# Two buffers for each copied partial sum, fewer waits, and ScalarE for the third copy, in a Strassen-form MoE and MLP stack

## The chip, the core and the metric

The kernel runs on one core of one Trainium2 chip. The core's engines run on their own and meet only at semaphores: TensorE (PE) for matmuls, with its weight loads shown apart (PEld), VectorE (DVE), ScalarE (ACT), GpSimd (POOL) and SyncE (SP, which here only starts DMA transfers). The metric is the device time of one execution in microseconds.

## The reference, cut to what matters

```
x = x + (x @ W_base.T + b_base + 2 * lora(x, cond_8))            # two samples of 1024 x 256
x = x + (x @ (sum_g cond_8[g] * weight[g] * mask).T + bias)
x = x + moe(x)      # shared gated MLP + the two best of 8 experts, 256 -> 1024 -> 256 each:
                    #   out += we * (gelu_tanh(x @ gate_w) * (x @ up_w)) @ down_w
x = x + l3(x)       # one expert per sample, 256 -> 512 -> 256:
                    #   (silu(x @ Wu.T + bu) * (x @ Wg.T + bg)) @ Wd.T + bd
```

All is fp32. The kernel gets near that accuracy from a faster matmul format by splitting each operand in a rounded part (`_hi`) and the rest (`_lo`) and making three matmuls of each product: hi·hi, lo·hi, hi·lo.

## The kernel before, in words

The first 30 us make the first two layers, whose weights are small. What follows, nearly all of the time, is the main loop over 28 blocks (`NSB`): 12 blocks for the MoE of sample 0, 12 for sample 1, then 2 and 2 for the last layer. `FIRST = [0, 12, 24, 26]` holds the first block of each of these four groups. A block makes 256 hidden units for 1024 tokens, as a 2 x 2 tiling (2 unit tiles, 2 token chunks of 512) of gate and of up.

Each such 2 x 2 tile product is made by Strassen's scheme in Winograd's form, with seven products instead of eight. `j = 2n` is gate and `j = 2n + 1` is up of block n. Per j the seven are `m1` to `m7`, 3 matmuls of 512 columns each (lines 726, 730, 734). Partial sums are shared through four PSUM banks: `m1` goes to `a_ps`; ScalarE's `seed` (line 517) copies it to `b_ps[j % 2]`, on which `m6`, `m7` and `m4` then pile up; between these the bank is copied out at two points, `copy_u2` after `m6` (ScalarE, line 525) and `copy_u3` after `m7` (VectorE, line 975). `m2` finishes tile 0 in `a_ps`. `m5` and `m3` pile up in `e_ps`, and VectorE adds the two copies to it: `add_c22` (line 982) after `m5`, `add_c12` (line 990) after `m3`. For gate the sums go to `g_f`, for up they stay in `u_f`.

The tiles then pass ScalarE's `nonlinear` (gate, lines 542 and 546), VectorE's `gate(n, i)` (gate times up, lines 1012 and 1017), ScalarE's `high_h` (line 553) and VectorE's `low_h` (line 1024), which split the hidden tile, and `down(n, i)` on TensorE (lines 794 and 798, 6 matmuls). A tile is called by its place i in the order (0, 2, 1, 3).

The work of every engine is written out in a fixed order, and every engine runs its list strictly in that order. On TensorE one block is, for j = 2n and again for 2n + 1: `m6(j), m2(j), down(n-1, ..), m7(j), m5(j), m1(j+1), down(n-1, ..), m4(j), m3(j)`: 66 matmuls of 512 columns.

`u_f` has one buffer for the u2 copy and one for the u3 copy. So `copy_u2(2n)` waits until `gate(n-1, 3)` has read the last up tile (line 524), `copy_u2(2n+1)` waits for `add_c12(2n)` (line 522), and `copy_u3` waits in the same way (lines 971 to 974). `m7(j)` waits for `copy_u2(j)` and `m4(j)` for `copy_u3(j)`.

Beside this, for the weights of block n + 1, GpSimd forms the four combined blocks (`combine`) and all `_lo` parts of weights (`low_a1, low_a22, low_s, low_dn`), and ScalarE the `_hi` parts (`high_a1, high_a22, high_s, high_dn`). At a new group the combined token operands T1 to T4 are made by `combine_t`, `high_t` and `low_t`; in the MoE they are spread over five blocks, for the last group (26) they are made within block 25.

## Time and profile before

| | us |
|---|---|
| median of 3 runs | 538.12 (537.77 to 538.73) |
| profiled execution | 534.21 |
| its span, first to last instruction | 532.4 |
| TensorE busy (modelled ends) | 479.5 |
| VectorE busy | 388.1 |
| ScalarE busy | 291.2 |
| GpSimd busy | 295.9 |

A profile is one execution. Its rows give the start and the length of each instruction and, in square brackets, how long its engine stood idle before it and what released it. A matmul's end is modelled: two neighbours overlap in the rows, so its length isn't its price; the distance between two starts is.

### The profile page before, as it was taken

What the parts mean: (1) busy time and instruction counts of PE and PEld (TensorE: products, weight loads), DVE (VectorE), ACT (ScalarE), POOL (GpSimd) and SP (SyncE); (2) the same over time, 40 slices, a digit from 0 to 9 for tenths busy, and PEclk for the clock granted to TensorE, in tenths of its full rate; (3) what the DMA queues carried; (4) which work ended last, traced back from release to release, by engine and by line L of the source; (5) the groups of instructions that cost most, each with busy time, mean ns of one, the idle gap of its engine ahead of it and who ended that gap; (6) DMA issues with size and microseconds to landing.
All of it is one profiled execution on the core that took longest, in us unless ns stands there. A gap on an engine that the chain in (4) does not pass through costs nothing. (4 is left out here: it accounts for less than half of the span.)

```text
span 532.4 us, 6906 instructions
## 1 busy us (share of the span) xinstructions
PE 479.5 (90%) x2056; PEld 376.7 (71%) x2056; DVE 388.1 (73%) x522; ACT 291.2 (55%) x566; POOL 295.9 (56%) x293
## 2 busy tenths in 40 slices
PE   5988999888998999999898889989999998978986
PEld 4866678666777777777677667777777776766764
DVE  2986767787877667566777878776677776877866
ACT  5446455656466554665446564665546645565452
POOL 0338457465755757556575656557575574467500
PEclk9999999999999999999999999999999999988999
DMA  7920030065560301103012030030300000000024
GB/s 168 357 89 2 0 105 15 0 162 78 90 149 0 120 1 60 59 1 119 0 55 65 2 118 0 1 119 2 118 0 2 1 0 1 1 1 1 1 41 119
DMA packets 58645, 29.57 MB, mean 56 GB/s; under 512 B 40560, under 2 KB 52464, under 8 KB 58608
## 3 DMA queue, kind: packets, MB, share of 16 engines
q1 hardware_dynamic: 58608, 29.13, 20.5%
q8 instruction: 17, 0.28, 0.2%
q14 instruction: 20, 0.16, 0.1%
HBM read 27.02 MB, written 2.10 MB: 55 GB/s over the span
## 5 line engine op out<-in xcount | busy, mean ns | idle before, releaser
L726 PE MATMUL bank<-t_hi,gu_hi 128*128 128x512 f32 x392 | 160.5, 409 | 39.6 <-ACT u_f L525 33.9
L1024 DVE TENSOR_TENSOR h_lo<-g_f,h_hi 128x512 fp32r<-128x512 f32 x112 | 93.3, 833 | 88.7 <-ACT h_hi L553 88.6
L734 PE MATMUL bank<-t_lo,gu_hi 128*128 128x512 f32 x392 | 156.0, 398 | 1.6 <-DVE t_lo L966 1.6
L730 PE MATMUL bank<-t_hi,gu_lo 128*128 128x512 f32 x392 | 155.8, 398 | 0.0
L403 POOL TENSOR_TENSOR gu_lo<-s_f,gu_hi 128x512 fp32r<-128x512 f32 x56 | 83.9, 1498 | 84.1 <-ACT gu_hi L504 84.1
L726 PEld LDWEIGHTS bank<-t_hi,gu_hi 128*128 128x128 f32 x392 | 74.0, 189 | 72.6 <-ACT u_f L525 49.4
L525 ACT ACTIVATE u_f<-bank 128x512 f32<-128x512 f32 x56 | 33.4, 597 | 128.0 <-DVE g_f L1012 74.5
L392 POOL TENSOR_TENSOR gu_lo<-raw_gu,gu_hi 128x256 fp32r<-128x256 f32 x56 | 46.7, 835 | 83.8 <-ACT gu_hi L491 83.8
L553 ACT ACTIVATE h_hi<-g_f 128x512 fp32r<-128x512 f32 x112 | 67.7, 631 | 46.7 <-DVE g_f L1012 36.4
L734 PEld LDWEIGHTS bank<-t_lo,gu_hi 128*128 128x128 f32 x392 | 74.1, 189 | 20.4 <-DVE t_lo L966 2.4
L794 PE MATMUL bank<-h_hi,dn_hi 128*128 128x512 f32 x224 | 88.6, 395 | 0.0
L794 PE MATMUL bank<-h_hi,dn_lo 128*128 128x512 f32 x224 | 88.2, 394 | 0.0
L730 PEld LDWEIGHTS bank<-t_hi,gu_lo 128*128 128x128 f32 x392 | 74.2, 189 | 15.4
L798 PE MATMUL bank<-h_lo,dn_hi 128*128 128x512 f32 x224 | 69.6, 392 | 0.5 <-DVE h_lo L1024 0.5
L1012 DVE SCALAR_TENSOR_TENSOR g_f<-g_f,w_pass,u_f 128x512 f32<-128x512 f32 x48 | 53.9, 1122 | 1.7
L794 PEld LDWEIGHTS bank<-h_hi,dn_lo 128*128 128x128 f32 x224 | 42.4, 189 | 10.4 <-DVE x_f L943 0.5
L794 PEld LDWEIGHTS bank<-h_hi,dn_hi 128*128 128x128 f32 x224 | 42.4, 189 | 10.1
L798 PEld LDWEIGHTS bank<-h_lo,dn_hi 128*128 128x128 f32 x224 | 42.3, 189 | 10.1 <-DVE h_lo L1024 0.9
L517 ACT ACTIVATE bank<-bank 128x512 f32<-128x512 f32 x56 | 32.9, 587 | 25.2 <-PE bank L734 25.2
L408 POOL TENSOR_TENSOR dn_lo<-raw_dn,dn_hi 128x512 fp32r<-128x512 f32 x28 | 36.1, 1291 | 15.2 <-ACT dn_hi L510 15.2
L1012 DVE SCALAR_TENSOR_TENSOR g_f<-g_f,w_pass,bank 128x512 f32<-128x512 f32 x48 | 35.4, 738 | 12.0 <-PE bank L734 12.0
L378 POOL TENSOR_TENSOR s_f<-raw_gu 128x256 f32<-128x256 f32 x28 | 32.0, 1144 | 20.9 <-DMA raw_gu<-in_L_cond_shared_up_dram 20.9
(108 smaller groups left out, 592.3 us busy)
## 6 DMA issues: line engine op xcount, KB each, us to landing
raw_gu<-n_L_cond_skill_gate_dram SPq DMA_DIRECT2D x8, 512.0 KB, 4.1
raw_gu<-in_L_cond_skill_up_dram SPq DMA_DIRECT2D x8, 512.0 KB, 5.5
raw_dn<-n_L_cond_skill_down_dram SPq DMA_DIRECT2D x8, 512.0 KB, 6.3
l_nat<-in_L_cond_weight_dram SPq DMA_DIRECT2D x4, 512.0 KB, 5.9
x_nat<-in_x_dram SPq DMA_DIRECT2D x4, 512.0 KB, 9.8
raw_gu<-_L_cond_shared_gate_dram SPq DMA_DIRECT2D x4, 512.0 KB, 5.7
raw_gu<-in_L_cond_shared_up_dram SPq DMA_DIRECT2D x4, 512.0 KB, 7.4
raw_dn<-_L_cond_shared_down_dram SPq DMA_DIRECT2D x4, 512.0 KB, 7.8
```

Source lines behind the costliest of these rows:

```text
L392: nc.gpsimd.tensor_tensor(gu_lo[:, n % 2, a, A11:A22, :], raw_gu[:, n // 2 % QPP, a, :, j * P:(j + 1) * P], gu_hi[:, n % 2, a, A11:A22, :] ...
L403: nc.gpsimd.tensor_tensor(gu_lo[:, n % 2, a, S1:, :], s_f[:, a, :, :], gu_hi[:, n % 2, a, S1:, :].bitcast(F32), ALU.subtract).then_inc(sc_ ...
L408: nc.gpsimd.tensor_tensor(dn_lo[:, n % 2, :, :], raw_down(n), dn_hi[:, n % 2, :, :].bitcast(F32), ALU.subtract).then_inc(dn_lo_ok, 1)
L525: nc.scalar.activation(u_f[:, 0, :], b_ps[j % 2][:, :], ACT.Copy).then_inc(u2_cp, 1)
L553: nc.scalar.activation(h_hi[:, t, :], g_f[:, t, :], ACT.Copy).then_inc(hhi_ok, 1)
L726: nc.tensor.matmul(bank[:, :], gu_hi[:, n % 2, a, w, :], t_hi[b][:, t, :], start=start, stop=False, skip_group_check=True)
L730: nc.tensor.matmul(bank[:, :], gu_lo[:, n % 2, a, w, :], t_hi[b][:, t, :], start=False, stop=False, skip_group_check=True)
L734: nc.tensor.matmul(bank[:, :], gu_hi[:, n % 2, a, w, :], t_lo[b][:, t, :], start=False, stop=True, skip_group_check=True).then_inc(made, 1)
L794: nc.tensor.matmul(acc[2 * m + c][:, :], w[:, n % 2, u, m * P:(m + 1) * P], h_hi[:, t, :], start=first and w is dn_lo, stop=False, skip_gr ...
L798: mm = nc.tensor.matmul(acc[2 * m + c][:, :], dn_hi[:, n % 2, u, m * P:(m + 1) * P], h_lo[:, t, :], start=False, stop=(n == LAST[group] an ...
L1012: nc.vector.scalar_tensor_tensor(out=g_f[:, t, :], in0=g_f[:, t, :], scalar=w_pass[:, group, p:p + 1], in1=lin, op0=ALU.mult, op1=ALU.mult ...
L1024: nc.vector.tensor_tensor(h_lo[:, t, :], g_f[:, t, :], h_hi[:, t, :].bitcast(F32), ALU.subtract).then_inc(hlo_ok, 1)
```

## The change

- `u_f` gets two buffers for each copy, by the parity of j, and the waits in `copy_u2` and `copy_u3` that guarded the single buffer are gone.
- `copy_u3` is made by ScalarE. On VectorE its two instructions per block go; on ScalarE two come in, after `high_h(n-1, 3)` and after `high_h(n, 0)`.
- Waits that another wait or the order already implies are left out on ScalarE, VectorE and TensorE. Where TensorE waited first for a `_hi` part and within a product for the `_lo` part, it now waits for the `_lo` part at the start (in `m1`, `m6`, `m4` and `down`).
- ScalarE: `seed(2n+1)` stands ahead of `high_s(n+1, 0)`. In block 0 it comes right after `copy_u3(0)`.
- TensorE's start: `m2(0)` stands behind `m_product(1)`; VectorE makes `b_eff` ahead of `m_lo`.
- Block 25: the operands of group 26 are split in another order, and one of them on GpSimd instead of VectorE. In the last block `low_h(27, 2)` stands ahead of `gate(27, 3)`.
- SyncE starts the last layer's weight loads at two points, one for each sample. A tile `pad` of 32 bytes a partition is put ahead of `t_hi0`.

```diff
         g_f = sb("g_f", [P, 4, MOVE])
-        u_f = sb("u_f", [P, 2, MOVE])
+        u_f = sb("u_f", [P, 2, 2, MOVE])
         h_hi = sb("h_hi", [P, 4, MOVE], F32R)
         h_lo = sb("h_lo", [P, 4, MOVE], F32R)
 
...
+        pad = sb("pad", [P, 8])
...
-                if q == 2 * QPP - 1:
+                if q in (2 * QPP - 1, 2 * QPP + 1):
                     sp.wait_ge(x2_mm, 4 * B)
-                    for b in range(B):
-                        load_l3(b)
+                    load_l3((q - 2 * QPP + 1) // 2)
...
             for n in range(NSB):
-                if n == FIRST[3] - 1:
-
-                    pool.wait_ge(*x_ready(3, 1, 1))
-                    nc.gpsimd.tensor_tensor(t_f(T3 - T1), x_block(1, 1, 1), x_block(1, 0, 1), ALU.subtract
-                                            ).then_inc(t_ok[T3], 1)
                 if n == FIRST[3]:
                     low_t(3, T4)
                     low_t(3, B22)
                 if n + 1 < NSB:
                     weights(n + 1)
+                if n == FIRST[3] - 1:
+
+                    pool.wait_ge(*x_ready(3, 1, 1))
+                    nc.gpsimd.tensor_tensor(t_f(T3 - T1), x_block(1, 1, 1), x_block(1, 0, 1), ALU.subtract
+                                            ).then_inc(t_ok[T3], 1)
                 low_dn(n)
                 if n == FIRST[3] - 1:
+                    low_t(3, B21)
                     low_t(3, T1)
...
             def high_a1(n, a):
-                act.wait_ge(*gu_loaded(n))
-                if n >= 2:
-                    act.wait_ge(m3_mm, 2 * (n - 2) + a + 1)
+                if a == 0:
+                    act.wait_ge(*gu_loaded(n))
                 j = 2 * (n % 2)
                 nc.scalar.activation(gu_hi[:, n % 2, a, A11:A22, :],
                                      raw_gu[:, n // 2 % QPP, a, :, j * P:(j + 1) * P], ACT.Copy).then_inc(a1_hi, 1)
 
             def high_a22(n):
-                act.wait_ge(*gu_loaded(n))
-                if n >= 2:
-                    act.wait_ge(m3_mm, 2 * (n - 2) + 2)
                 nc.scalar.activation(gu_hi[:, n % 2, :, A22, :], raw_block(n, 1, 1), ACT.Copy).then_inc(a22_hi, 1)
 
             def high_s(n, a):
-                act.wait_ge(s_ok, 4 * n + 4)
-                if n >= 2:
-                    act.wait_ge(m3_mm, 2 * (n - 2) + a + 1)
+                if a == 0:
+                    act.wait_ge(s_ok, 4 * n + 4)
                 nc.scalar.activation(gu_hi[:, n % 2, a, S1:, :], s_f[:, a, :, :], ACT.Copy).then_inc(sc_hi, 1)
 
             def high_dn(n):
                 act.wait_ge(*dn_loaded(n))
-                if n >= 2:
-                    act.wait_ge(down_mm, 4 * (n - 1))
                 nc.scalar.activation(dn_hi[:, n % 2, :, :], raw_down(n), ACT.Copy).then_inc(dn_hi_ok, 1)
 
             def seed(j):
 
                 act.wait_ge(m1_mm, j + 1)
-                if j >= 2:
-                    act.wait_ge(h_ok if j % 2 else g_ok, 4 * (j // 2 - 1) + 3)
+                if j >= 2 and j % 2 == 0:
+                    act.wait_ge(g_ok, 4 * (j // 2 - 1) + 3)
                 nc.scalar.activation(b_ps[j % 2][:, :], a_ps[:, :], ACT.Copy).then_inc(m1_cp, 1)
 
             def copy_u2(j):
                 act.wait_ge(m6_mm, j + 1)
-                if j % 2:
-                    act.wait_ge(c12_ok, j)
-                elif j:
-                    act.wait_ge(h_ok, 4 * (j // 2))
-                nc.scalar.activation(u_f[:, 0, :], b_ps[j % 2][:, :], ACT.Copy).then_inc(u2_cp, 1)
+                nc.scalar.activation(u_f[:, j % 2, 0, :], b_ps[j % 2][:, :], ACT.Copy).then_inc(u2_cp, 1)
+
+            def copy_u3(j):
+                act.wait_ge(m7_mm, j + 1)
+                nc.scalar.activation(u_f[:, j % 2, 1, :], b_ps[j % 2][:, :], ACT.Copy).then_inc(u3_cp, 1)
 
...
                 t = ORDER[i]
-                if n:
+                if n and t in (0, 1):
...
             def high_h(n, i):
                 t = ORDER[i]
                 act.wait_ge(h_ok, 4 * n + i + 1)
-                if n:
-                    act.wait_ge(down_mm, 4 * (n - 1) + i + 1)
                 nc.scalar.activation(h_hi[:, t, :], g_f[:, t, :], ACT.Copy).then_inc(hhi_ok, 1)
 
             xt_high(0, 0)
@@ -585,12 +577,20 @@
                     copy_u2(2 * n)
                     nonlinear(n, 0)
                     high_h(n - 1, 2)
+                    if n == FIRST[3] - 1:
+                        high_t(3, B11)
+                        high_t(3, B21)
                     high_h(n - 1, 3)
+                copy_u3(2 * n)
+                if n == 0:
+                    seed(1)
                 if n + 1 < NSB:
                     high_a1(n + 1, 0)
                     high_a22(n + 1)
+                if n:
+                    seed(2 * n + 1)
+                if n + 1 < NSB:
                     high_s(n + 1, 0)
-                seed(2 * n + 1)
...
@@ -598,12 +598,13 @@
 
                 copy_u2(2 * n + 1)
                 nonlinear(n, 3)
-                if n == FIRST[3] - 1:
-                    high_t(3, B11)
                 high_h(n, 0)
+                copy_u3(2 * n + 1)
                 if n + 1 < NSB:
                     high_s(n + 1, 1)
                 high_dn(n)
+                if n == FIRST[3] - 1:
+                    high_t(3, T2)
                 if n + 1 < NSB:
                     seed(2 * n + 2)
                 high_h(n, 1)
...
                 if n == FIRST[3] - 1:
-                    for i in (T2, B21, T3, T1, T4, B22):
+                    for i in (T3, T1, T4, B22):
                         high_t(3, i)
...
             def m1(j):
                 n, a = j // 2, j % 2
-                pe.wait_ge(a1_hi, j + 1)
+                pe.wait_ge(a1_lo, j + 1)
                 if j:
                     pe.wait_ge(h_ok if a == 0 else g_ok, 4 * ((j - 1) // 2) + 1)
-                product(j, a_ps, A11, B11, True, m1_mm, (a1_lo, j + 1))
+                product(j, a_ps, A11, B11, True, m1_mm)
 
             def m2(j):
-                pe.wait_ge(m1_cp, j + 1)
                 product(j, a_ps, A12, B21, False, m2_mm)
 
             def m6(j):
                 pe.wait_ge(m1_cp, j + 1)
-                pe.wait_ge(sc_hi, j + 1)
-                product(j, b_ps[j % 2], S2, T2, False, m6_mm, (sc_lo, j + 1))
+                pe.wait_ge(sc_lo, j + 1)
+                product(j, b_ps[j % 2], S2, T2, False, m6_mm)
 
             def m7(j):
                 pe.wait_ge(u2_cp, j + 1)
@@ -767,9 +765,11 @@
                 product(j, e_ps, S1, T1, True, m5_mm)
 
             def m4(j):
+                n, a = j // 2, j % 2
                 pe.wait_ge(u3_cp, j + 1)
-                pe.wait_ge(a22_hi, j // 2 + 1)
-                product(j, b_ps[j % 2], A22, T4, False, m4_mm, (a22_lo, j // 2 + 1))
+                if a == 0:
+                    pe.wait_ge(a22_lo, n + 1)
+                product(j, b_ps[j % 2], A22, T4, False, m4_mm)
...
                 if i == 0:
-                    pe.wait_ge(dn_hi_ok, n + 1)
                     pe.wait_ge(dn_lo_ok, n + 1)
-                pe.wait_ge(hhi_ok, 4 * n + i + 1)
+                pe.wait_ge(hlo_ok, 4 * n + i + 1)
                 for m in range(KD):
                     for w in (dn_lo, dn_hi):
                         nc.tensor.matmul(acc[2 * m + c][:, :], w[:, n % 2, u, m * P:(m + 1) * P], h_hi[:, t, :],
                                          start=first and w is dn_lo, stop=False, skip_group_check=True)
-                pe.wait_ge(hlo_ok, 4 * n + i + 1)
...
             m1(0)
-            m2(0)
             pe.wait_ge(w1b_ok, KD)
             pe.wait_ge(be_ok, 1)
             m_product(1)
+            pe.wait_ge(m1_cp, 1)
+            m2(0)
             m6(0)
...
             def m_low(b):
+                dve.wait_ge(be_mm, b + 1)
+                dve.wait_ge(s_b1, 16)
+                nc.vector.tensor_tensor(b_eff[:, b, :], be_bank(b)[:, 0:KD], b1_col[:, :], ALU.add).then_inc(be_ok, 1)
                 dve.wait_ge(mhi_ok, b + 1)
                 nc.vector.tensor_tensor(m_lo[:, b, :, :].rearrange("p k d -> p (k d)"), m_bank(b)[:, :],
                                         m_hi[:, b, :, :].rearrange("p k d -> p (k d)").bitcast(F32),
                                         ALU.subtract).then_inc(mlo_ok, 1)
-                dve.wait_ge(be_mm, b + 1)
-                dve.wait_ge(s_b1, 16)
-                nc.vector.tensor_tensor(b_eff[:, b, :], be_bank(b)[:, 0:KD], b1_col[:, :], ALU.add).then_inc(be_ok, 1)
...
-            def copy_u3(j):
-                dve.wait_ge(m7_mm, j + 1)
-                if j % 2:
-                    dve.wait_ge(c22_ok, j)
-                elif j:
-                    dve.wait_ge(h_ok, 4 * (j // 2 - 1) + 2)
-                nc.vector.tensor_copy(u_f[:, 1, :], b_ps[j % 2][:, :]).then_inc(u3_cp, 1)
-
             def add_c22(j):
                 dve.wait_ge(m5_mm, j + 1)
                 dve.wait_ge(u3_cp, j + 1)
                 if j and j % 2 == 0:
                     dve.wait_ge(hlo_ok, 4 * (j // 2 - 1) + 2)
-                nc.vector.tensor_tensor(u_f[:, 1, :] if j % 2 else g_f[:, 2, :], e_ps[:, :], u_f[:, 1, :], ALU.add
+                nc.vector.tensor_tensor(u_f[:, 1, 1, :] if j % 2 else g_f[:, 2, :], e_ps[:, :], u_f[:, j % 2, 1, :], ALU.add
                                         ).then_inc(c22_ok, 1)
 
             def add_c12(j):
                 dve.wait_ge(m3_mm, j + 1)
-                dve.wait_ge(u2_cp, j + 1)
                 if j and j % 2 == 0:
                     dve.wait_ge(hlo_ok, 4 * (j // 2 - 1) + 4)
-                nc.vector.tensor_tensor(u_f[:, 0, :] if j % 2 else g_f[:, 3, :], e_ps[:, :], u_f[:, 0, :], ALU.add
+                nc.vector.tensor_tensor(u_f[:, 1, 0, :] if j % 2 else g_f[:, 3, :], e_ps[:, :], u_f[:, j % 2, 0, :], ALU.add
                                         ).then_inc(c12_ok, 1)
...
                     xt_low(1, 1)
                 else:
                     add_c12(2 * n - 1)
                     gate(n - 1, 3)
                     low_h(n - 1, 2)
-                    copy_u3(2 * n)
                     add_c22(2 * n)
                     low_h(n - 1, 3)
...
                 low_h(n, 0)
-                copy_u3(2 * n + 1)
                 add_c22(2 * n + 1)
                 gate(n, 1)
...
                 if n == FIRST[3] - 1:
-                    for i in (T2, B21, T3):
-                        low_t(3, i)
+                    low_t(3, T3)
 
             add_c12(2 * NSB - 1)
+            low_h(NSB - 1, 2)
             gate(NSB - 1, 3)
-            low_h(NSB - 1, 2)
             low_h(NSB - 1, 3)
```

ScalarE, a regular block of the main loop, from `copy_u2(2n)` (first row) to `nonlinear(n, 3)` (last). Before:

```order
L525 ACTIVATE u_f<-bank 128x512
L542 ACTIVATE g_f<-bank 128x512
L553 ACTIVATE h_hi<-g_f 128x512 x2
L491 ACTIVATE gu_hi<-raw_gu 128x256
L498 ACTIVATE gu_hi<-raw_gu 128x2x128
L504 ACTIVATE gu_hi<-s_f 128x512
L517 ACTIVATE bank<-bank 128x512
L542 ACTIVATE g_f<-g_f 128x512
L491 ACTIVATE gu_hi<-raw_gu 128x256
L542 ACTIVATE g_f<-bank 128x512
L525 ACTIVATE u_f<-bank 128x512
L542 ACTIVATE g_f<-g_f 128x512
```

The same engine and place now (the last row is `copy_u2(2n+1)`):

```order
L515 ACTIVATE u_f<-bank 128x512
L536 ACTIVATE g_f<-bank 128x512
L545 ACTIVATE h_hi<-g_f 128x512 x2
L519 ACTIVATE u_f<-bank 128x512
L491 ACTIVATE gu_hi<-raw_gu 128x256
L495 ACTIVATE gu_hi<-raw_gu 128x2x128
L511 ACTIVATE bank<-bank 128x512
L500 ACTIVATE gu_hi<-s_f 128x512
L536 ACTIVATE g_f<-g_f 128x512
L491 ACTIVATE gu_hi<-raw_gu 128x256
L536 ACTIVATE g_f<-bank 128x512
L515 ACTIVATE u_f<-bank 128x512
```

L519 is `copy_u3(2n)`, between `high_h(n-1, 3)` and the weight splits; L511 is `seed(2n+1)`, which has changed places with L500, `high_s(n+1, 0)`.

VectorE, from `gate(n-1, 2)` to `add_c12(2n)`. Before:

```order
L1012 SCALAR_TENSOR_TENSOR g_f<-g_f,w_pass,bank 128x512
L990 TENSOR_TENSOR u_f<-bank,u_f 128x512
L1012 SCALAR_TENSOR_TENSOR g_f<-g_f,w_pass,u_f 128x512
L1024 TENSOR_TENSOR h_lo<-g_f,h_hi 128x512
L975 COPY u_f<-bank 128x512
L982 TENSOR_TENSOR g_f<-bank,u_f 128x512
L1024 TENSOR_TENSOR h_lo<-g_f,h_hi 128x512
L990 TENSOR_TENSOR g_f<-bank,u_f 128x512
```

The same place now:

```order
L1002 SCALAR_TENSOR_TENSOR g_f<-g_f,w_pass,bank 128x512
L980 TENSOR_TENSOR u_f<-bank,u_f 128x512
L1002 SCALAR_TENSOR_TENSOR g_f<-g_f,w_pass,u_f 128x512
L1014 TENSOR_TENSOR h_lo<-g_f,h_hi 128x512
L973 TENSOR_TENSOR g_f<-bank,u_f 128x512
L1014 TENSOR_TENSOR h_lo<-g_f,h_hi 128x512
L980 TENSOR_TENSOR g_f<-bank,u_f 128x512
```

The COPY is gone and nothing else has moved; VectorE's `add_c22` (L973) now needs what ScalarE's L519 wrote.

## Rows read from the trace of the kernel before

**Rows 1.** The page, busy time of TensorE, its share of the span, instructions.
```profile
PE 479.5 (90%) x2056; PEld 376.7 (71%) x2056; DVE 388.1 (73%) x522; ACT 291.2 (55%) x566; POOL 295.9 (56%) x293
```
**Rows 2.** Waits of TensorE: who released it, us in total, times, longest.
```profile
PE bank L726 <- ACT u_f L525: 33.9, 31, 2.7
...
PE bank L726 <- ACT bank L517: 3.0, 2, 2.4
```
**Rows 3.** Chronology where block 12 starts: start, length, engine, line [idle before].
```profile
242.45 1.15 DVE L1024 TENSOR_TENSOR h_lo<-g_f,h_hi 128x512 fp32r<-128x512 f32 x1 [0.70 <-ACT h_hi L553]
...
242.71 0.40 PE L726 MATMUL bank<-t_hi,gu_hi 128*128 128x512 f32 x1
...
243.17 0.40 PE L734 MATMUL bank<-t_lo,gu_hi 128*128 128x512 f32 x1
...
243.52 0.73 DVE L1012 SCALAR_TENSOR_TENSOR g_f<-g_f,w_pass,bank 128x512 f32<-128x512 f32 x1
...
244.18 0.68 DVE L990 TENSOR_TENSOR u_f<-bank,u_f 128x512 f32<-128x512 f32 x1
...
244.90 0.75 DVE L1012 SCALAR_TENSOR_TENSOR g_f<-g_f,w_pass,u_f 128x512 f32<-128x512 f32 x1
245.03 0.62 PE L798 MATMUL bank<-h_lo,dn_hi 128*128 128x512 f32 x2
245.74 0.60 ACT L525 ACTIVATE u_f<-bank 128x512 f32<-128x512 f32 x1 [3.33 <-DVE g_f L1012]
...
246.39 0.50 PE L726 MATMUL bank<-t_hi,gu_hi 128*128 128x512 f32 x1 [0.74 <-ACT u_f L525]
...
246.73 0.40 PE L730 MATMUL bank<-t_hi,gu_lo 128*128 128x512 f32 x1
```
**Rows 4.** The same view by engine: TensorE, VectorE and GpSimd in block 11.
```profile
230.08 0.50 PE L726 MATMUL bank<-t_hi,gu_hi 128*128 128x512 f32 x1 [0.74 <-ACT u_f L525]
...
238.74 0.69 DVE L975 COPY u_f<-bank 128x512 f32<-128x512 f32 x1
...
240.26 1.49 DVE L1012 SCALAR_TENSOR_TENSOR g_f<-g_f,w_pass,u_f 128x512 f32<-128x512 f32 x1
...
232.64 0.75 POOL L398 TENSOR_TENSOR gu_lo<-raw_gu,gu_hi 128x256 fp32r<-128x256 f32 x1
...
238.66 1.29 POOL L403 TENSOR_TENSOR gu_lo<-s_f,gu_hi 128x512 fp32r<-128x512 f32 x1 [2.88 <-ACT gu_hi L504]
239.92 1.28 POOL L408 TENSOR_TENSOR dn_lo<-raw_dn,dn_hi 128x512 fp32r<-128x512 f32 x1
```
**Rows 5.** TensorE, first matmul of m7(2n) in block 1 and in block 27.
```profile
61.56 0.50 PE L726 MATMUL bank<-t_hi,gu_hi 128*128 128x512 f32 x1 [1.09 <-ACT u_f L525]
...
507.79 0.50 PE L726 MATMUL bank<-t_hi,gu_hi 128*128 128x512 f32 x1 [2.12 <-ACT u_f L525]
```
**Rows 6.** Stretches: us, busy (x) PE, PEld, DVE, ACT, POOL, granted clock, DMA share, GB/s.
```profile
465.00:470.00 5.00, 2.28 (x8) 1.57 (x7) 3.15 (x5) 1.88 (x4) 3.77 (x4) 0.86 0.00 0
...
485.00:490.00 5.00, 4.13 (x10) 2.94 (x10) 4.23 (x5) 2.04 (x5) 4.54 (x3) 0.66 0.01 2
```
**Rows 7.** GpSimd, the operands of the last group (block 26).
```profile
485.46 3.26 POOL L413 TENSOR_TENSOR t_lo<-x_nat,t_hi 128x512 fp32r<-128x512 f32 x2 [3.37 <-ACT t_hi L483]
```
**Rows 8.** The groups by line: count, busy us, mean ns, idle before with releasers.
```profile
L975 DVE COPY u_f<-bank 128x512 f32<-128x512 f32 x56 | 38.4, 686 | 0.0
L525 ACT ACTIVATE u_f<-bank 128x512 f32<-128x512 f32 x56 | 33.4, 597 | 128.0 <-DVE g_f L1012 74.5 <-DVE g_f L990 38.2 <-DVE g_f L1017 12.6
```
**Rows 9.** ScalarE and TensorE in block 0, around `seed(1)`.
```profile
41.62 1.08 ACT L473 ACTIVATE t_hi<-bank 128x512 fp32r<-128x512 f32 x2 [0.35 <-PE bank L667]
...
42.80 0.40 PE L726 MATMUL bank<-t_hi,gu_hi 128*128 128x512 f32 x1
...
46.73 0.50 PE L726 MATMUL bank<-t_hi,gu_hi 128*128 128x512 f32 x1 [2.37 <-ACT bank L517]
```
**Rows 10.** TensorE, the last group's last hidden tiles.
```profile
524.01 0.73 PE L798 MATMUL bank<-h_lo,dn_hi 128*128 128x512 f32 x2 [0.46 <-DVE h_lo L1024]
```

13 lines of the change are left out of this document (6 added, 7 removed).

## The prediction, made before the changed kernel ran

> **What bounds the kernel now.** I read the page first, then the waits of TensorE, then the chronology around the longest kind of wait. The page gives TensorE 90% of the span and no other engine more than 73% [rows 1]; modelled ends overlap, so the distance between starts is what counts. From 242.71 to 245.03 ten matmuls start, 0.232 us apart [rows 3]. A block of 66 costs 66 x 0.232 = 15.31 us when nothing waits. Blocks 11 and 12 have their first m7 at 230.08 and 246.39 [rows 3, 4], 16.31 us apart, so one wait costs 1.00 us. The profile calls it 0.74: the end of the matmul before it is modelled 0.40 after its start, not 0.23 (0.17 more), and the matmul that restarts is followed only after 0.34 us, not 0.23 (0.11 more) [rows 3]. I use idle + 0.28 for each wait.
>
> The waits list names one culprit: 31 waits, 33.9 us, all for ScalarE's L525, `copy_u2` [rows 2]. The chronology shows what that copy stood behind [rows 3]. At 242.45 VectorE splits a hidden tile, then come `gate(11, 2)`, `add_c12(23)` and `gate(11, 3)`, one after another, up to 245.65. Only then may `copy_u2(24)` overwrite the single buffer; it starts at 245.74, and m7 at 246.39. Its own input was ready long before: m6's last pass starts at 243.17 and ends at 243.57. TensorE had come to m7 at 245.03 + 2 x 0.232 = 245.49. The kernel is TensorE-bound with a stall of a buffer in each block.
>
> **What goes.** With the second buffer `copy_u2(24)` starts 0.09 us after m6's end (the gap between 245.65 and 245.74), at 243.66, and ends at 244.26, 1.23 us before TensorE comes to m7. What stands ahead of it on ScalarE is `high_h(n-1, 1)`, for which the same wait of VectorE's long gate holds: that gate ends at 240.26 + 1.49 = 241.75 [rows 4], the split 0.6 later, again before 243.66. So a regular block has no wait at m7. What is late next is m5: it needs e_ps read by `add_c12`, which ends at 244.18 + 0.68 = 244.86 [rows 3], and it would start 0.70 us after m7, at 246.19: 1.33 us to spare.
>
> Over all blocks: m7 of block 1 starts at 61.56 and of block 27 at 507.79 [rows 5], 446.2 us for 26 blocks; 26 x 15.31 = 398.1. The excess is 48.1 us. Thirty of the 31 waits lie in it: 33.9 - 1.1 = 32.8, and 30 x 0.28 = 8.4, together 41.2. The clock is the next piece. After the 2.7 us wait [rows 2] the granted clock is 0.86 in 465 to 470, and 0.66 in 485 to 490 [rows 6], so between the two levels it stands at 1.2 GHz for 2 x (1 - 0.86) x 5 = 1.4 and 3.4 us; half of that work time is lost, some 2.4 us. The rest, 4.5 us, are the operands of block 26 and small pieces. 48.1 us is what a main loop without any wait gains.
>
> **What is added.** `copy_u3` on ScalarE. VectorE's copy has 56 x 686 ns = 38.4 us; ScalarE's copy of the same shape has 597 ns [rows 8], so ScalarE goes from 291 to about 325 us busy, in a span near 490: 66%. VectorE falls to 350, 71%. Neither bounds. On the path: in Rows 4 VectorE copies at 238.74, right as m7(23) ends, with ScalarE free; the new copy starts as early and ends 0.09 us sooner, so the adds and gates behind it keep their places. m4(j) stands 3.5 us behind m7(j)'s start (m7, m5, m1 at 0.70 each, down at 1.39), the copy is ready at 0.86 + 0.09 + 0.60 = 1.55: 1.9 us to spare. I cost it at nothing; the cover is gone only if ScalarE stands in `high_h` when m7 ends. `high_s(n+1, 1)` and `high_dn(n)` start up to 1.3 us later, since they stood where the copy now is or wait behind it; GpSimd's L403 and L408 [rows 4] then end near 242.5 instead of 241.2, and the down product that needs L408 comes at 244.1. Nothing.
>
> The waits left out cost nothing where another is implied. Where TensorE now asks for the `_lo` part at the start, it asks up to 0.23 us earlier in a product and 4 x 0.23 = 0.93 us earlier in `down`. Inside the loop the hidden tiles are a third of a block old and this is hidden; at the end it is not, see below. SyncE's split loads, `pad`: nothing, bounded by 1 us to either side, since no wait of TensorE names a transfer in the main loop.
>
> **The lock between VectorE and GpSimd.** VectorE's gate from two SBUF tensors takes 1.49 us at 240.26 and 0.75 us at 244.90 [rows 3, 4]; the slow one began while GpSimd's L408 ran. The copy that leaves VectorE reads PSUM and keeps 686 ns in all 56 [rows 8], so it was never part of this. The Trainium skill, "GPSIMD Engine Reference", section Key points, says that GpSimd shares its SBUF interfaces with VectorE and contends with VectorE instructions that have two SBUF inputs. By that rule, with which these rows agree, 38.4 us less on VectorE frees nothing of the shared part, and an estimate that counts busy time alone is too hopeful. Worked from rows: per block GpSimd has 3 operations of 1.29 and 7 of 0.74, 9.1 us, VectorE two such gates of 0.75 and four splits of 0.69, 4.3 us: 13.4 of 15.31. In the 10 blocks that make the MoE's next operands VectorE adds one to three more, 0.7 to 2.1 us: up to 15.5. These blocks can run late by a few tenths; their price lies between 0 and 5 us, I take 1.
>
> **What comes new.** Block 26's operands: GpSimd splits them as late as 485.46 to 488.72 [rows 7] for products due at 484 to 486. Without its stalls TensorE comes earlier relative to VectorE and GpSimd, and the work from the last `take` to the first product is the same but for its order. Bounds 0 (the new order hides it) and 7 (two waits of the 3.26 us kind); I take 4, nearer the row. The clock may fall there again: 0 to 3, I take 1.6. The end: `down` of the last tiles asks 0.93 us earlier for the split on which it already waits 0.46 [rows 10], and VectorE is further behind; 0 to 3, I take 1.5.
>
> Block 0: `seed(1)` releases m6(1) at 46.73 [rows 9]. Now `copy_u3(0)` follows the two L473 that end at 42.70 (+0.5 us for m4(0), from 42.80), seed is done at 43.7, and m6(1) follows m4 and m3 at 43.25 + 1.40 = 44.65: 2.1 us. Block 1's own wait, 1.09 + 0.28, goes too. Together 3.5, less what the late token operands keep of it; 1.5 to 5, I take 3.0.
>
> **Sum.** 48.1 + 3.0 - 1 - 4 - 1.6 - 1.5 = 43.0 us. The profiled execution of 534.2 would be 491.2 (span 489.4). The median shown is 538.1, 3.9 above the profiled one; I carry that over: 495.1 us.
>
> **The rivals.**
> A, the forecast: 491 to 500 us. For it: 1.2, 1.3 and 1.9 us of slack, each wider than any single jitter in the rows but the lock's 0.74.
> B, the lock and ScalarE's strict order keep small waits in many half blocks: a late gate delays `high_h`, this the copy, this m7 or m4. Priced at 0.35 us in each of 52 half blocks: 18 us given back, 513 us; a third of that 501. For it the 13.4 of 15.31 us; against it that one 0.74 delay is less than every slack.
> C, no new wait at all and a full clock: 538.1 - 48.1 - 4 = 486 us. Against it Rows 7.
> D, the buffer was not the cause: another condition comes at the same time as the removed one, and m7 or m5 goes no sooner; 538 us. Against it the 1.33 us of m5.
> E, slower: ScalarE becomes the place where all chains meet. `copy_u3` behind a waiting `high_h` makes both m4 and the next m7 late in every half block. It decides from 48/52 = 0.92 us per half block on; at 1.1 us it is 57 us against 48: 547 us. For it: 20 instructions a block in strict order, three of them behind VectorE. Against it: ScalarE's `copy_u2` already stands idle 128 us for others [rows 8], so there is room.
>
> **How the numbers follow.** A 0.70, B 0.15, C 0.07, D 0.03, E 0.05. A change of 0.2% (1.1 us) is about what a measurement of this kernel can tell. Faster 0.92, same 0.03, slower 0.05. The likeliest gives 495; its own range is 490 to 501. The range 486 to 509 takes in C and the better part of B.
>
> **What would show it.** TensorE's waits for the u2 copy fall from 31 to a handful; first m7s of regular blocks stand 15.3 us apart; the new copy's group on ScalarE reads 56 x 0.60; waits that remain name `add_c12` or the operands of block 26, and lie after 430 us; the gates from two SBUF tensors keep their two lengths. I am wrong if blocks stay above 15.8 us apart, if L975's successor on ScalarE is named by waits of m4 in most blocks, or if the granted clock falls in the middle of the loop.

## The result, and the profile after

The changed kernel takes 482.14 us (median of 4 runs, 481.52 to 482.32), the kernel before on the same chip 538.42 (4 runs): a ratio of 0.895, 95% interval 0.894 to 0.897. Forecast were 495 us with a range of 486 to 509. The direction and the mechanism held; the gain is larger than forecast, and the time lies below the range.

The profiled execution takes 481.52 us, its span 479.6. The page's busy line, against [rows 1]:

```profile
PE 459.8 (96%) x2056; PEld 376.2 (78%) x2056; DVE 377.5 (79%) x465; ACT 321.4 (67%) x622; POOL 310.2 (65%) x294
```

The waits of TensorE, in the columns of [rows 2]:

```profile
PE bank L635 <- ACT diag L448: 5.6, 1, 5.6
PE bank L635 <- DMA l_nat<-in_L_cond_weight_dram: 2.2, 1, 2.2
PE bank L733 <- POOL t_lo L413: 1.8, 1, 1.8
PE bank L793 <- DVE h_lo L1014: 1.8, 2, 1.4
PE bank L727 <- DVE g_f L980: 1.7, 3, 0.6
PE bank L733 <- DVE t_lo L965: 1.5, 2, 1.1
...
PE bank L727 <- ACT u_f L519: 0.3, 1, 0.3
```

The 31 waits for the u2 copy (now L515) are all gone. What is left in the main loop is short and named as forecast: `add_c12` (L980) three times, and the operands of block 26. But not all of it lies after 430 us, as the prediction had it: two of the waits for `add_c12` stand at 109 and 275 us. The chronology where block 12 starts, the place of [rows 3]:

```profile
219.23 0.60 ACT L515 ACTIVATE u_f<-bank 128x512 f32<-128x512 f32 x1 [1.05 <-PE bank L733]
...
219.71 0.39 PE L793 MATMUL bank<-h_hi,dn_lo 128*128 128x512 f32 x1
...
219.80 0.68 DVE L980 TENSOR_TENSOR u_f<-bank,u_f 128x512 f32<-128x512 f32 x1
...
220.51 1.25 DVE L1002 SCALAR_TENSOR_TENSOR g_f<-g_f,w_pass,u_f 128x512 f32<-128x512 f32 x1
220.62 0.62 PE L796 MATMUL bank<-h_lo,dn_hi 128*128 128x512 f32 x2
...
221.07 0.39 PE L727 MATMUL bank<-t_hi,gu_hi 128*128 128x512 f32 x1
...
221.75 0.39 PE L727 MATMUL bank<-t_hi,gu_hi 128*128 128x512 f32 x1
...
222.34 0.58 ACT L519 ACTIVATE u_f<-bank 128x512 f32<-128x512 f32 x1
...
224.47 0.39 PE L727 MATMUL bank<-t_hi,gu_hi 128*128 128x512 f32 x1
...
236.03 0.39 PE L727 MATMUL bank<-t_hi,gu_hi 128*128 128x512 f32 x1
```

The copy of u2 starts at 219.23, while the gate that it used to wait for starts only at 220.51. It ends at 219.83, m7 starts at 221.07 with no bracket behind it: 1.24 us to spare. m5 starts at 221.75, 1.27 after `add_c12` has ended; m4 at 224.47, 1.55 after the new copy. The first two are the slacks of the prediction (1.23 and 1.33). For m4 it had 1.9: the new copy starts 0.4 us after m7's last pass has ended (221.53 + 0.39), since ScalarE stands in `high_h(11, 3)` until then.

But look at the distances between starts. Four matmuls of `down` lie between 219.71 and 220.62, 0.227 us each, and the next block's m7 is at 236.03, 14.96 us after 221.07: 66 matmuls of 0.2267 us. In the kernel before they stood 0.232 apart at the same granted clock of 1.00, and the prediction took that for fixed. The stretch from 185 to 235 us shows clock and count (columns as in [rows 6]):

```profile
185.00:235.00 50.00, 50.00 (x222) 41.39 (x221) 36.51 (x43) 34.21 (x67) 35.69 (x34) 1.00 0.20 64
...
435.00:440.00 5.00, 5.00 (x16) 3.94 (x16) 3.97 (x5) 3.04 (x6) 5.00 (x4) 0.66 0.00 0
```

The first matmul of m7 in block 1 and in block 27, against [rows 5], and the tail, against [rows 10]:

```profile
55.38 0.39 PE L727 MATMUL bank<-t_hi,gu_hi 128*128 128x512 f32 x1
...
453.41 0.39 PE L727 MATMUL bank<-t_hi,gu_hi 128*128 128x512 f32 x1
...
469.74 0.50 PE L793 MATMUL bank<-h_hi,dn_lo 128*128 128x512 f32 x1 [1.40 <-DVE h_lo L1014]
```

Block 1 comes 6.2 us earlier than before, and its distance to block 27 is 398.0 us, not 446.2. The groups by line, against [rows 8]:

```profile
L515 ACT ACTIVATE u_f<-bank 128x512 f32<-128x512 f32 x56 | 33.4, 596 | 34.1 <-PE bank L733 33.4
...
L519 ACT ACTIVATE u_f<-bank 128x512 f32<-128x512 f32 x56 | 33.0, 589 | 11.8 <-PE bank L733 11.7
```

The u2 copy now stands idle for its own input (PE), no longer for VectorE.

### The profile page after: what moved, and what is told of

Read it like the earlier page. It is cut to its first block, busy times and chain, and to the rows that moved or that the text cites. A ratio compares the mean times of both kernels' runs of the same rounds, so it can differ in the third digit from the quotient of the medians.

```text
span 479.6 us, 6388 instructions
## 1 busy us (share of the span) xinstructions
PE 459.8 (96%) x2056; PEld 376.2 (78%) x2056; DVE 377.5 (79%) x465; ACT 321.4 (67%) x622; POOL 310.2 (65%) x294
## 4 chain that ended last, share of the span: by engine, by line
PE 59%; DVE 10%; POOL 3%; ACT 3%; issue 3%; DVEq 0%
PE bank L793 14%; PE bank L727 13%; PE bank L733 12%; PE bank L729 12%; PE bank L796 7%; DVE g_f L1007 2%; DVE g_f L1002 2%; DVE t_lo L965 1%; DVE h_lo L1014 1%; POOL t_lo L413 1%; ACT h_hi L545 1%; DVE u_f L973 1%; DVE x_f L1025 1%; DVE u_f L980 1%; DVE g_f L980 1%
## 5 line engine op out<-in xcount | busy, mean ns | idle before, releaser
L727 PE MATMUL bank<-t_hi,gu_hi 128*128 128x512 f32 x392 | 154.5, 394 | 2.3 <-DVE g_f L980 1.7
L733 PE MATMUL bank<-t_lo,gu_hi 128*128 128x512 f32 x392 | 153.3, 391 | 3.3 <-POOL t_lo L413 1.8
L729 PE MATMUL bank<-t_hi,gu_lo 128*128 128x512 f32 x392 | 153.1, 391 | 0.0
L1014 DVE TENSOR_TENSOR h_lo<-g_f,h_hi 128x512 fp32r<-128x512 f32 x112 | 105.0, 938 | 37.5 <-ACT h_hi L545 37.4
L403 POOL TENSOR_TENSOR gu_lo<-s_f,gu_hi 128x512 fp32r<-128x512 f32 x56 | 77.3, 1380 | 85.4 <-ACT gu_hi L500 85.4
L545 ACT ACTIVATE h_hi<-g_f 128x512 fp32r<-128x512 f32 x112 | 70.5, 630 | 58.0 <-DVE g_f L1002 46.5
L1002 DVE SCALAR_TENSOR_TENSOR g_f<-g_f,w_pass,u_f 128x512 f32<-128x512 f32 x48 | 67.0, 1395 | 1.7
L392 POOL TENSOR_TENSOR gu_lo<-raw_gu,gu_hi 128x256 fp32r<-128x256 f32 x56 | 45.3, 809 | 27.6 <-ACT gu_hi L491 27.6
L408 POOL TENSOR_TENSOR dn_lo<-raw_dn,dn_hi 128x512 fp32r<-128x512 f32 x28 | 48.5, 1731 | 12.4 <-ACT dn_hi L504 12.4
L515 ACT ACTIVATE u_f<-bank 128x512 f32<-128x512 f32 x56 | 33.4, 596 | 34.1 <-PE bank L733 33.4
L519 ACT ACTIVATE u_f<-bank 128x512 f32<-128x512 f32 x56 | 33.0, 589 | 11.8 <-PE bank L733 11.7
```

Of the source, the lines that this page charges most:

```text
L392: nc.gpsimd.tensor_tensor(gu_lo[:, n % 2, a, A11:A22, :], raw_gu[:, n // 2 % QPP, a, :, j * P:(j + 1) * P], gu_hi[:, n % 2, a, A11:A22, :] ...
L403: nc.gpsimd.tensor_tensor(gu_lo[:, n % 2, a, S1:, :], s_f[:, a, :, :], gu_hi[:, n % 2, a, S1:, :].bitcast(F32), ALU.subtract).then_inc(sc_ ...
L408: nc.gpsimd.tensor_tensor(dn_lo[:, n % 2, :, :], raw_down(n), dn_hi[:, n % 2, :, :].bitcast(F32), ALU.subtract).then_inc(dn_lo_ok, 1)
L515: nc.scalar.activation(u_f[:, j % 2, 0, :], b_ps[j % 2][:, :], ACT.Copy).then_inc(u2_cp, 1)
L545: nc.scalar.activation(h_hi[:, t, :], g_f[:, t, :], ACT.Copy).then_inc(hhi_ok, 1)
L727: nc.tensor.matmul(bank[:, :], gu_hi[:, n % 2, a, w, :], t_hi[b][:, t, :], start=start, stop=False, skip_group_check=True)
```

## The experiments

What had to be explained was the distance of 0.2267 us, then the rest of the miss. All ratios are against the kernel before, run on the same chip. "Block" is the distance between the first m7 of blocks 10 and 11, where no kernel with two buffers has a wait.

### The stalls or the waits inside products?

**e1**, the kernel before with two buffers only (`add_c22`, `add_c12` and `gate` read the same buffers):

```diff
-        u_f = sb("u_f", [P, 2, MOVE])
+        u_f = sb("u_f", [P, 2, 2, MOVE])
             def copy_u2(j):
-                if j % 2:
-                    act.wait_ge(c12_ok, j)
-                elif j:
-                    act.wait_ge(h_ok, 4 * (j // 2))
-                nc.scalar.activation(u_f[:, 0, :], ...
+                nc.scalar.activation(u_f[:, j % 2, 0, :], ...
             def copy_u3(j):          # VectorE, its guard gone in the same way
```

> The kernel before with two buffers for both copies and without the waits that guarded the single ones; the u3 copy stays on VectorE and TensorE keeps its waits inside products. All theories: the 31 waits for the u2 copy go. Open is the distance between neighbouring matmuls, 0.232 us before and 0.2267 after. Theory W (TensorE's waits inside a product and inside down hold it at 0.232): the distance stays near 0.232, blocks stand 15.2 to 15.3 us apart, time 538 - 48 + 4 = 490 to 496. Theory S (each stall slows the matmuls behind it; without stalls they run at 0.2267): blocks 14.96 apart, 482 to 487. Theory L (the place of the tiles in SBUF, moved by u_f's 4 KB and pad's 32 B): between the two, 486 to 495. My pick is W.

Measured: 496.05 us, ratio 0.925 (0.921 to 0.929). m7 in blocks 10 and 11:

```profile
199.88 0.40 PE L722 MATMUL bank<-t_hi,gu_hi 128*128 128x512 f32 x1
...
215.19 0.40 PE L722 MATMUL bank<-t_hi,gu_hi 128*128 128x512 f32 x1
```

No bracket, so no wait, and 15.31 us: the forecast block of 66 x 0.232. The buffers alone bring 42 of the 56 us. Without stalls the distance is still 0.232, so theory S has fallen.

**e2**, the kernel before with TensorE's new waits alone, and **e3**, the kernel after with the old ones back. The edit of e3 (e2 is its reverse; `m1` and `m6` likewise):

```diff
             def m4(j):
-                pe.wait_ge(a22_lo, n + 1)
-                product(j, b_ps[j % 2], A22, T4, False, m4_mm)
+                pe.wait_ge(a22_hi, n + 1)
+                product(j, b_ps[j % 2], A22, T4, False, m4_mm, (a22_lo, n + 1))
             def down(n, i):
-                pe.wait_ge(hlo_ok, 4 * n + i + 1)
+                pe.wait_ge(hhi_ok, 4 * n + i + 1)
...
+                pe.wait_ge(hlo_ok, 4 * n + i + 1)     # ahead of the last two matmuls
```

> The kernel before with TensorE's changes of waits alone: the low part is asked for at the start of m1, m6, m4 and down, no wait inside them. The single buffer and its 31 waits stay. Theory W: between two stalls the distance falls from 0.232 toward 0.227 us; but a block is then paced by the chain through the buffer, which starts at the same m7, so the gain is only part of the 9 us: 530 to 538. Theory S and L: the distance stays 0.232, time 538.

> The kernel after with TensorE's waits put back inside products and down (first the rounded part, then the rest within). Nothing else is undone. Theory W: the distance between neighbouring matmuls goes back to 0.232 us, 28 x 66 x 0.0053 = 9.8 us: 489 to 492. Theory S and L: 0.2267 stays, 482 (within 1.5).

Measured: e2 539.75 us, ratio 1.003 (1.000 to 1.007); e3 481.46 us (481.15 to 485.52), ratio 0.896 (0.893 to 0.899), block 14.96 us. Theory W, my pick, has fallen: waits that are already met cost TensorE nothing, inside a product or ahead of it.

### The place of the operands in SBUF

What was left of the diff was the tile `pad`. The program's list of tiles gives their places: in the kernel before, the weights (`gu_hi`, `gu_lo`, `dn_hi`, `dn_lo`) and `h_hi`, `h_lo` start on a multiple of 128 bytes within a partition, `t_hi` and `t_lo` of both groups at 96 modulo 128. With the 32 bytes of `pad` they start at 0 too.

**e6**, the kernel after without it: `-        pad = sb("pad", [P, 8])`

> The kernel after without the 32-byte pad, nothing else. Theory L: distance back at 0.232, 27.5 x 66 x 0.0053 = 9.6 us: 490 to 493. Theory S, or a cause in the other engines' lists: 482.

Measured: 488.53 us (488.42 to 489.50), ratio 0.909 (0.905 to 0.913), block 15.31:

```profile
193.80 0.40 PE L726 MATMUL bank<-t_hi,gu_hi 128*128 128x512 f32 x1
...
209.11 0.40 PE L726 MATMUL bank<-t_hi,gu_hi 128*128 128x512 f32 x1
```

So the pad sets the distance. It is worth 6.4 us in the medians, 8.0 in the profiled executions, less than 9.6. In part this is because the waits where operands are made shrink with the longer blocks: blocks 5 and 16, at 15.91 in the kernel after, cost 15.7 here, and over blocks 4, 5 and 14 to 16 it is 1.7 us.

**e7**, e1 with the pad, and **e5**, the kernel before with the pad alone: `+        pad = sb("pad", [P, 8])` ahead of `t_hi0`.

> The kernel before with two buffers for both copies (as in the first experiment) and the pad. Theory L: the first experiment's blocks of 15.31 become 14.96, time 496.0 - 9.6 = 486.4 (484.5 to 488). The 4 us left to the kernel after would be block 0's new order. Other theories: 496.

> The kernel before with the 32-byte pad alone: in the program t_hi and t_lo of both groups start at 32 bytes past a multiple of 64 without it and on a multiple of 64 with it. Theory L (that place makes the matmuls that read t_hi and t_lo slow): distance 0.2267 instead of 0.232; of the 66 matmuls of a block, 54 lie between m7 and the last product on which the gate, and so the u2 copy, depends, and the other 12 lie beside VectorE's chain and ScalarE's copy: each block 54 x 0.0053 = 0.29 shorter and its wait 0.06 longer, so 27 x 0.29 = 7.7: 529 to 532. Theory S (stalls): 538, distance 0.232. Theory W has fallen.

Measured: e7 491.73 us, ratio 0.914 (0.909 to 0.918), block 14.97. The pace is the forecast one, the time is not: it lies above the expected 484.5 to 488. From block 1 to block 27 e7 takes 402.1 us where e1 takes 407.0, a gain of 4.9 and not of 9.1: the blocks around the making of the MoE's operands stay near their old length (15.39, 15.33 and 16.53 for blocks 6, 7 and 8, in e1 15.54, 15.35 and 16.49). The kernel after takes 398.0 over the same way. Three of e7's waits in the loop, 1.20, 1.38 and 1.90 us, name the seed (L518), which stands behind `high_s` there as in the kernel before; the kernel after has none of them. That the new place of `seed(2n+1)` removed them is likely, but it was not run by itself outside block 0.

e5 536.36 us, ratio 0.998 (0.996 to 1.001): no gain that can be told. Its m7 in block 11:

```profile
229.56 0.50 PE L727 MATMUL bank<-t_hi,gu_hi 128*128 128x512 f32 x1 [0.94 <-ACT u_f L526]
```

The wait is 0.94 us where it was 0.74 [rows 4], and the block 16.20 where it was 16.31. I had expected 0.29 us a block. The rows show where the rest went. In e5 the gate of [rows 4] and the u2 copy behind it are these:

```profile
239.59 1.54 DVE L1013 SCALAR_TENSOR_TENSOR g_f<-g_f,w_pass,u_f 128x512 f32<-128x512 f32 x1
...
245.11 0.60 ACT L526 ACTIVATE u_f<-bank 128x512 f32<-128x512 f32 x1 [3.32 <-DVE g_f L1013]
```

From m7 to the start of `gate(11, 1)` it is 10.03 us instead of 10.18, the gate takes 1.54 instead of 1.49, and from its end to the copy it is 3.98 instead of 3.99. So 0.15 us is all that the faster matmuls give; the last 4 us of the block run through ScalarE and VectorE alone, and there TensorE only waits longer.

Which place is it? **e8** makes the pad 96 bytes. **e11** puts 64 bytes ahead of `gu_hi` (and 96 as pad, so that t stays at 0). **e16** puts 64 bytes between `t_hi` and `t_lo`. **e13** and **e17** put one tile of 64 or of 96 bytes ahead of all, which moves every operand alike:

```diff
+        pad_top = sb("pad_top", [P, 16])      # e17: [P, 24]
         x_f = sb("x_f", [P, KD, B * T])
```

> The kernel after with a pad of 96 bytes instead of 32: t_hi and t_lo start on a multiple of 64 that is none of 128. If a multiple of 64 is enough: distance 0.2267, 482 (within 1.5). If it takes 128: 0.229 to 0.232, 486 to 492.

> The kernel after with gu_hi, gu_lo, dn_hi and dn_lo (the weights, 128 columns each, that TensorE loads) 64 bytes further, and t_hi, t_lo still on a multiple of 128. Theory M (it is the moving operand's place that counts): distance 0.2267, 482. Rival: the place of any operand counts; 64 bytes gave 0.2305 with t_hi and t_lo, so up to the same here: 486 to 487.

> The kernel after with t_lo of both groups alone 64 bytes past a multiple of 128, t_hi and all weights still on one. One matmul in three of a product reads t_lo, 14 of 66 in a block. Theory E (each matmul pays for its own operands): 14/42 of the 0.25 us a block that moving both gave: block 15.04, 483.5 to 484.5, and only the distance at t_lo's matmul grows. Theory Q (a misplaced operand throws the pipeline of loads and matmuls off for those that follow too): 15.1 to 15.2, 485 to 487.

> The kernel after with a tile of 64 bytes ahead of all others: every operand of TensorE (t, h, gu, dn, high and low parts) lies 64 bytes past a multiple of 128. Theory A (absolute place: an operand off a multiple of 128 costs): no operand is on one any more, distance 0.2305 or more, 486 to 492. Theory R (relative: it costs where weights and moving operand differ in their place): all are alike, distance 0.2267, 482. My pick is A.

> The kernel after with a tile of 96 bytes ahead of all others: all operands of TensorE lie at 96 modulo 128, the place that t_hi and t_lo have in the kernel before (there against weights at 0, distance 0.232). Theory R (only the difference between the places of weights and moving operand modulo 128 counts): 0.2267, 482. Rival (a place off a multiple of 64 costs by itself, whatever the other's place): 0.230 to 0.232, 487 to 492.

Measured, with the start modulo 128 of each operand:

| kernel | gu, dn | h | t_hi | t_lo | block, us | a matmul, us | median, us |
|---|---|---|---|---|---|---|---|
| after, e3 | 0 | 0 | 0 | 0 | 14.96 | 0.2267 | 482.1, 481.5 |
| e6 (and e1) | 0 | 0 | 96 | 96 | 15.31 | 0.232 | 488.5 (496.1) |
| e8 | 0 | 0 | 64 | 64 | 15.21 | 0.2305 | 486.7 |
| e16 | 0 | 0 | 0 | 64 | 15.24 | 0.231 | 487.0 |
| e11 | 64 | 0 | 0 | 0 | 15.18 | 0.230 | 486.2 |
| e13 | 64 | 64 | 64 | 64 | 14.96 | 0.2267 | 482.5 |
| e17 | 96 | 96 | 96 | 96 | 14.96 | 0.2267 | 482.2 |

The rows of e8, e16 and e17 behind it, one fence each:

```profile
193.24 0.40 PE L727 MATMUL bank<-t_hi,gu_hi 128*128 128x512 f32 x1
...
208.45 0.40 PE L727 MATMUL bank<-t_hi,gu_hi 128*128 128x512 f32 x1
```

```profile
193.17 0.39 PE L729 MATMUL bank<-t_hi,gu_hi 128*128 128x512 f32 x1
...
208.41 0.39 PE L729 MATMUL bank<-t_hi,gu_hi 128*128 128x512 f32 x1
```

```profile
191.05 0.39 PE L728 MATMUL bank<-t_hi,gu_hi 128*128 128x512 f32 x1
...
206.01 0.39 PE L728 MATMUL bank<-t_hi,gu_hi 128*128 128x512 f32 x1
```

Theory A, again my pick, has fallen and R holds: in the places tried, what counts is the difference between the places of weights and moving operand modulo 128, not the place. All at 96 is as fast as all at 0. e16 says that it isn't each matmul for itself: 14 of the 66 matmuls of a block read `t_lo`, and moving it alone costs 0.28 us a block, as much as moving `t_hi` with it. Theory E has fallen for Q: neighbours pay. How the loads and the reads meet in hardware no run here shows.

### The copy on ScalarE

**e4**, the kernel after with `copy_u3` on VectorE, ahead of `add_c22`:

```diff
             # vector
+            def copy_u3(j):
+                dve.wait_ge(m7_mm, j + 1)
+                nc.vector.tensor_copy(u_f[:, j % 2, 1, :], b_ps[j % 2][:, :]).then_inc(u3_cp, 1)
```

> The kernel after with the u3 copy on VectorE again, at its old place ahead of add_c22, with two buffers. If the move costs and brings nothing, as I had it in the prediction: 482 to 484. If VectorE's 38 us more bring waits for its adds and gates (its own order is full at 415 of 480 us): 487 to 500. Theory S, W and L all leave the distance between matmuls at 0.2267 here.

Measured: 484.55 us (483.05 to 486.15), ratio 0.901 (0.897 to 0.904). From block 1 to block 27 it takes 398.9 us against 398.0. The rest lies ahead of block 1, in the profiled execution 3.6 us, and 3.3 of them ahead of 34 us, where no u3 copy has run yet: TensorE waits 1.3 us longer for the first layers' inputs there, and the granted clock is 0.66 from 15 to 20 us. So the move is worth about 1 us in the loop, and the rest is not the edit's. What became of VectorE's 38.4 us of copies? Its busy time fell only from 388.1 to 377.5. Three groups of the kernel after:

```profile
L1014 DVE TENSOR_TENSOR h_lo<-g_f,h_hi 128x512 fp32r<-128x512 f32 x112 | 105.0, 938 | 37.5 <-ACT h_hi L545 37.4
L1002 DVE SCALAR_TENSOR_TENSOR g_f<-g_f,w_pass,u_f 128x512 f32<-128x512 f32 x48 | 67.0, 1395 | 1.7
...
L408 POOL TENSOR_TENSOR dn_lo<-raw_dn,dn_hi 128x512 fp32r<-128x512 f32 x28 | 48.5, 1731 | 12.4 <-ACT dn_hi L504 12.4
```

and the same gate in e4:

```profile
L1000 DVE SCALAR_TENSOR_TENSOR g_f<-g_f,w_pass,u_f 128x512 f32<-128x512 f32 x48 | 54.1, 1128 | 1.7
```

The gate from two SBUF tensors takes 1395 ns on average against 1128. In e4 one of the two gates of a block runs beside GpSimd and takes 1.53 us, the other takes 0.75; in the kernel after both run beside it, with 1.61 and 1.25. The second gate starts only 0.17 us earlier than in e4, counted from m7; it is GpSimd that comes later. The new copy on ScalarE stands ahead of `high_s` and `high_dn`, so GpSimd's L408 starts 10.80 us after m7 instead of 9.58, and its next `combine` then lies under the gate. 48 x 0.267 = 12.8 us go back there, and the splits of the hidden tiles take 938 ns against 903, 3.9 us more. Against the kernel before (1122 and 833 ns) the two groups take 13.1 and 11.7 us more. The Trainium skill, "GPSIMD Engine Reference", section Key points, has GpSimd contend with VectorE instructions of two SBUF inputs; these rows agree. None of it reached TensorE in a regular block.

### The start

**e9**, the kernel after with the old start (`m2(0)` ahead of `m_product(1)`, `m_lo` ahead of `b_eff`), and **e10**, with `seed(1)` of block 0 in its old place:

```diff
                 copy_u3(2 * n)
-                if n == 0:
-                    seed(1)
                 if n + 1 < NSB:
                     high_a1(n + 1, 0)
                     high_a22(n + 1)
...
                     high_s(n + 1, 0)
+                if n == 0:
+                    seed(1)
```

> The kernel after with the old start: TensorE makes m2(0) ahead of m_product(1), VectorE makes m_lo ahead of b_eff. In the kernel before, TensorE waited 0.9 us for b_eff and 0.9 for t_hi at this place, and the kernel after shows neither. Theory P (the start's order gave about 1.9 of the 6.2 us by which block 1 came earlier): 483.5 to 485, the waits for b_eff and t_hi are back. Rival D (those 1.9 us are chance in when the first DMAs land): 482.1 within 0.5.

> The kernel after with seed(1) in block 0 behind high_a1, high_a22 and high_s again. The prediction gave this term 2.1 us. If it holds: first m7 of block 1 stands 2 us later from m7(0), 484 to 484.5. Rival: TensorE now waits in block 0 for something else that comes as late, and the time stays at 482.

Measured: e9 484.23 us (484.05 to 485.87), with TensorE's waits for `b_eff` (0.9), for a seed (0.7) and for a low token part (0.9) back. (The wait for `t_hi` that the expectation names stands at 483.96 us in the kernel before, in block 26, and not at the start.) e10 485.57 us (483.94 to 485.96). In e10, ScalarE, TensorE and the granted clock (the last view has PE alone, then the clock):

```profile
43.53 0.63 ACT L500 ACTIVATE gu_hi<-s_f 128x512 fp32r<-128x512 f32 x1 [2.22 <-POOL s_f L386]
44.06 0.58 ACT L511 ACTIVATE bank<-bank 128x512 f32<-128x512 f32 x1
...
44.70 0.50 PE L727 MATMUL bank<-t_hi,gu_hi 128*128 128x512 f32 x1 [2.18 <-ACT bank L511]
```

```profile
45.00:50.00 5.00, 5.00 (x16) 0.66 0.01 3
```

The seed stood behind a weight split that waits for GpSimd. The stall is 2.2 us as forecast, but the clock falls behind it: 0.66 over 5 us is 3.4 us at 1.2 GHz, 1.7 us of work more. The kernel after has 1.00 there. So has the kernel before, behind its own wait of 2.37 us for the seed at 46.73 [rows 9]:

```profile
45.00:50.00 5.00, 3.27 (x14) 1.00 0.00 2
```

The same holds from 50 to 55 us. So e10's 1.7 us of clock are e10's own, and no part of what the change gained over the kernel before. What it gained there is read from the starts of the same products in both traces. `m4(0)` starts at 40.87 instead of 42.80, 1.9 us earlier: the new start (e9: 2.1 us in the medians). m6(1) starts at 42.46 instead of 46.73, another 2.3 us: the seed. m7 of block 1 starts at 55.38 instead of 61.56, another 1.9 us: its own wait, and matmuls that stand closer. Together 6.2 us.

### Block 25's operands, and a better kernel

**e15**, the kernel after with block 25's old order on ScalarE, VectorE and GpSimd. **e12** moves two pieces of GpSimd's into an idle time:

```diff
                 low_a1(n, 1)
+                if n == FIRST[3]:
+                    pool.wait_ge(*x_ready(3, 1, 1))
+                    nc.gpsimd.tensor_tensor(t_f(T3 - T1), ...)      # moved from behind weights(n + 1)
+                    low_t(3, B21)                                   # moved from behind low_dn(n)
                 low_s(n, 1)
```

**e14** is e12 with two more edits (`low_t(3, T2)` ahead of `gate(25, 1)` on VectorE; in the last block `down` asks for `hhi_ok` first and `hlo_ok` inside), **e18** is e12 with the second of them only.

> The kernel after with block 25's old order of the last group's operands on ScalarE, VectorE and GpSimd. In the kernel after blocks 26 and 27 take 5.1 + 1.5 us over 14.96. Theory N (the new order gave something): 483 to 488, the wait for the operands grows by 1 to 5 us. Rival (the order only renamed the wait): 482 within 0.7.

> A try at a better kernel: the kernel after, with GpSimd's two pieces for the last group (the difference T3 and the split of B21) moved into its 3.56 us idle time ahead of low_s(26, 1). In the kernel after TensorE waits 1.84 us for that B21 split (restart 0.28 on top) and then runs 3.4 us at the lower clock (1.7). If both go: 478 to 479. If T2's and T1's splits keep TensorE back as long: 480 to 482.

> The twelfth experiment's kernel, with two more edits: in block 25 VectorE splits T2 ahead of gate(25, 1), since TensorE waits 1.4 us there for a VectorE split; and in the last block alone, down asks for the rounded hidden tile first and for the rest inside, as the kernel before did in every block. If both work: 479.8 - 1.1 - 0.7 = 478.0 (477 to 479). If the wait moves to T3 or T1: 479 to 480.

> The twelfth experiment's kernel with one more edit: in the last block down asks for the rounded hidden tile first and for the rest inside. In the kernel after TensorE waits 1.4 us there for the VectorE split; with the inner wait it can run 4 x 0.23 = 0.9 us of matmuls first. 478.9 to 479.3; if the tail is bound by VectorE's last split and not by these matmuls: 479.8.

Measured: e15 481.20 us (480.05 to 481.59), no slower than the kernel after: for the last group's operands it has three waits for VectorE's token splits, 2.2 us together, and one of 0.3 for `t_hi`, where the kernel after has 1.09 and 1.84. No 5 us stretch of its loop has a fallen clock. The new order only renamed the wait. e12 479.77 us (479.69 to 479.88), ratio 0.892 (0.889 to 0.896). e14 481.36, e18 479.48 (478.95 to 482.33), ratio 0.890 (0.888 to 0.893). TensorE's wait in block 26, and the clock, in e12:

```profile
432.10 0.50 PE L732 MATMUL bank<-t_lo,gu_hi 128*128 128x512 f32 x1 [1.37 <-DVE t_lo L964]
```

```profile
435.00:440.00 5.00, 5.00 (x24) 4.13 (x23) 4.48 (x5) 2.22 (x5) 5.00 (x5) 1.00 0.02 3
```

and in e14, ScalarE first:

```profile
433.00 0.63 ACT L544 ACTIVATE h_hi<-g_f 128x512 fp32r<-128x512 f32 x1 [2.52 <-DVE g_f L1008]
...
436.25 0.50 PE L726 MATMUL bank<-t_hi,gu_hi 128*128 128x512 f32 x1 [2.10 <-ACT u_f L514]
```

```profile
435.00:440.00 5.00, 3.75 (x10) 2.69 (x11) 4.96 (x6) 3.99 (x9) 5.00 (x4) 0.70 0.00 2
```

e14 is a miss: the T2 split ahead of the gate made `high_h(25, 1)` late on ScalarE, behind it stood four token splits, and behind these `copy_u2(52)`: a wait of 2.1 us, and the lower clock once more. e12 and e18 beat both kernels: the five runs of e12 lie 1.6 us and more below all four of the kernel after, though on another chip. The waits are not what e12 saves: to the 1.37 us comes one of 1.61 at 443.77, for a u2 copy that stood behind `high_s` and GpSimd, 2.98 us together against 1.09 + 1.84 = 2.93. What differs is the clock: its mean is 0.998 to 1.000 in the five runs of e12, 0.991 to 0.996 in the four of the kernel after. e18's own edit is within the spread (0.3 us).

## Why the prediction was wrong

The mechanism was right, a size was not. The forecast of the profiled execution was 491.2, it took 481.5: 9.7 us. The median was to be 3.9 above it and was 0.6: 3.3 more. Of the 9.7, 6.7 lie between block 1 and block 27 (forecast 404.7, measured 398.0) and 3.2 ahead of block 1; the tail is 0.1 longer than forecast.

- **"What bounds the kernel now": a block costs 66 x 0.232.** This is the step that failed. The distance was read right in the kernel before and e1 has it too (15.31), but it was no constant: 0.2267 was possible at the same clock. Over 26 blocks (15.31 - 14.96) x 26 = 9.1 us, the largest piece of the miss. Even rival C, without any new wait, took 0.232 for its floor of 486.
- **"SyncE's split loads, pad: nothing, bounded by 1 us."** The bound rested on the waits alone, and a slower rate has no row among the waits. In the kernel after the pad carries 6.4 us (e6); in the kernel before it carries nothing that can be told (e5).
- **What goes, 48.1 us.** Right: e1 and e7 have no wait left at m7, and the slacks of m7, m5 and m4 came out at 1.24, 1.27 and 1.55. That the loop gained 48.2 is chance: 48.1 + 9.1 from the distance - 9.0 that came new. The split of the 48.1 has a reading that is wrong: the clock behind the wait of 2.7 us is 0.86 from 465 to 470, but 0.80 from 470 to 475 too, so it stands low for 3.4 us there and not 1.4, and the clock's share is 3.4 us, not 2.4. The total does not change by it. Nor does the prediction see that the buffers alone leave waits for the seed (e7); the change happened to move the seed as well.
- **What comes new, 4 + 1.6 + 1.** Forecast 6.6 us, measured 398.0 - 26 x 14.96 = 9.0: 5.1 in block 26 and 1.5 in block 27 (forecast 4 + 1.6), and 2.4 in blocks 4, 5 and 14 to 16, where operands are made (forecast 1). The wait of 1.84 us for GpSimd and the clock at 0.66 are the forecast ones. That the new order hid nothing (e15) was left open by the bounds.
- **Block 0 and 1, 3.0 us (1.5 to 5).** Measured 6.2. The seed's wait was sized right (2.1 against 2.3). The reordered start, for which the prediction has no term, gave 1.9 (e9: 2.1). Block 1's own wait and its closer matmuls gave 1.9 where 1.4 was forecast, and the 0.5 taken off for late token operands did not come. The clock has no part in it: it is 1.00 behind the wait of 2.37 [rows 9].
- **The copy on ScalarE, 0.** Near: about 1 us in the loop (e4).
- **The waits left out, 0.** Right: e2 and e3. The tail, from m7 of block 27 to the end, grew from 24.6 to 26.2 us, forecast 1.5; TensorE waits 1.40, 0.40 and 0.63 us there where it waited 0.46 [rows 10] and 0.29, 1.7 us more in sum, about the growth. Taking the wait for the low part inside `down` again (e18 against e12) gave 0.3 us, which the spread of the runs doesn't tell from nothing; what makes the splits late was not tested.
- **The lock, "the gates keep their two lengths".** Wrong in detail: only one of the 48 still takes 0.75 us, the mean is 1395 ns where e4 has 1128. The prediction had seen that GpSimd's splits move 1.3 us back and asked only whether TensorE needs them, not which gate they would then run beside. The price for TensorE was small, as forecast; rivals B and E did not come.
- **The carry of 3.9 us** from profile to median was one execution's difference. The profiled execution of the kernel before was at the low end: its runs in this study lie between 534 and 541.

## What to carry to other kernels

When one engine bounds the kernel, ask of its rate what you ask of its waits: divide a full stretch by its instructions, and if the same matmuls are seen at two distances at one granted clock, find out why before using either. Lay out weights and moving operands so that they start at the same place modulo 128 bytes; a small tile inserted for anything else can undo it, and 6.4 us, 1.3% of the time, hung on it here (e6). Read the granted clock of the stretch behind a long wait and do not infer it from another trace: it cost 1.7 us behind a wait of 2.18 in e10, and nothing behind one of 2.37 in the kernel before. And work that is moved must be followed to what stands behind it on its engine (e14).

## What the runs showed of the hardware

- Matmuls of 512 columns with a load of 128 columns each stand 0.2267 us apart when both operands start at the same place modulo 128 bytes (0, 64 and 96 tried), 0.230 to 0.231 when 64 apart, 0.232 when 96 apart. The Trainium skill, "SBUF — State Buffer", section Operand start alignment, lets an operand start at any multiple of its element size and says that this is about legality, not speed; here the start had a price in speed.
- After waits of 2.18 us (e10) and 2.10 us (e14) the granted clock falls to the lower level for about 3.4 us (0.66 in the 5 us behind each), and after waits of 1.09 and 1.84 us within 3 us in the kernel after (0.66). But it stays at 1.00 after waits of 2.37 and 2.12 us in the kernel before [rows 5, 9], and after 1.06 and 1.84 us within 3 us in e8. So the length of the waits does not decide it alone; what does was not found.
- A VectorE gate from two SBUF tensors takes 0.75 us where it overlaps GpSimd's instructions by at most 0.2 us, and mostly 1.25 to 1.61 us beside them; the gate with one input in PSUM keeps 0.74 us on average in both kernels.
